# Local attention: each layer's weights in five packs instead of two, loaded at other points, and another order of the work at the stages' beginnings

### Which function is being tuned?

```python
def layer(x, wqkv, qs, ks, wo, g, b, w1, b1, w2, b2):     # x: 512 tokens x 128 per core
    h = shift_tokens(x)                                   # upper 64 features come from the token before
    q, k, v = split(h @ wqkv, 3)                          # 128 x 3*1024 (l0ffn), 128 x 3*512 (l1ffn)
    q, k = rotate(l2norm(q) * qs), rotate(l2norm(k) * ks)
    o = local_attention(q, k, v)                          # own window and the one before
    x = x + o @ wo
    h = layernorm(shift_tokens(x)) * g + b
    a, gate = split(h @ w1 + b1, 2)
    return x + (a * gelu(gate)) @ w2 + b2
```

### What was edited?

The two packs per layer become five: `q`, `k`, `v`, `out` (`wo`) and `mlp` (`w1`, `w2`, biases). In `l0ffn` pack `q`, `k` or `v` of layer `l` is issued behind the shifted values of item `4(l-1)`, `4(l-1)+1` or `4(l-1)+2`; it waits for the split of the same third of the layer before. At a stage's beginning ScalarE and VectorE split only the first third ahead of the first item's input, VectorE clears the padding column of `hT`, GpSimd fills in another order, and the waits for its fills (now five) move behind the first input (VectorE) and ahead of the first scores (TensorE); ScalarE's is gone.

```diff
-    return (("wqkv", 3 * inner),), (
-        ("wo", inner // P * D), ("w1", 2 * HID), ("w2", HC * D), ("cols", 2 + 2 * HC))
+    return ((("q", inner),), (("k", inner),), (("v", inner),), (("wo", inner // P * D),),
+            (("w1", 2 * HID), ("w2", HC * D), ("cols", 2 + 2 * HC)))
+LAYER_PACKS = ("q", "k", "v", "out", "mlp")
...
-    "l0ffn": dict(first=(("l0ffn_qkv_1", "l0ffn_split_0"),),
+    "l0ffn": dict(first=(), last=(...
...
+for _l in range(1, DEPTH0):
+    for _t, _k in enumerate("qkv"):
+        LOADS["l0ffn"][NT * (_l - 1) + _t] = ((f"l0ffn_{_k}_{_l}", f"l0ffn_split_{_k}_{_l - 1}"),)
 for _l in range(2, DEPTH0):
-    LOADS["l0ffn"][NT * _l - 5] = ((f"l0ffn_qkv_{_l}", f"l0ffn_split_{_l - 1}"),)
-for _l in range(2, DEPTH0):
-    LOADS["l0ffn"][NT * _l - 1] = ((f"l0ffn_rest_{_l}", f"l0ffn_{_l - 2}"), *LOADS["l0ffn"].get(NT * _l - 1, ()))
+    LOADS["l0ffn"][NT * (_l - 1) + 3] = tuple((f"l0ffn_{_k}_{_l}", f"l0ffn_{_l - 2}") for _k in ("out", "mlp"))
...
     def pool(eng):
...
-        nc.gpsimd.memset(hT[:, :, 0:1].bitcast(F32), 0.0).then_inc(filled, 1)
+        tables(0)
+        nc.gpsimd.memset(least[:, :, :], 1e-24).then_inc(filled, 1)
         nc.gpsimd.tensor_copy(mask[:, :, :], mask_f).then_inc(filled, 1)
         nc.gpsimd.memset(kT[:, :, 0:WIN], 0.0).then_inc(filled, 1)
-        tables(0)
-        nc.gpsimd.memset(least[:, :, :], 1e-24).then_inc(filled, 1)
+        nc.gpsimd.memset(hid[:, :, HC - 1, :], 1.0).then_inc(filled, 1)
         nc.gpsimd.memset(vs[:, :, :], 0.0).then_inc(filled, 1)
-        nc.gpsimd.memset(hid[:, :, HC - 1, :], 1.0).then_inc(filled, 1)
...
     def act(eng):
...
-            eng.wait_ge(*loaded(f"qkv_{l}"))
+            eng.wait_ge(*loaded(f"{LAYER_PACKS[x]}_{l}"))
...
         def keep_normed(i):
+            if begins(i):
+                eng.wait_ge(*loaded(f"mlp_{i // NT}"))
...
-        for x in range(3):
-            upper_part(0, x)
-        eng.wait_ge(filled, FILLED)
+        upper_part(0, 0)
         for p in range(ITEMS + 3):
             if exists(p):
                 keep_input(p)
+            if p == 0:
+                upper_part(0, 1)
+                upper_part(0, 2)
...
     def dve(eng):
...
-        for x in range(3):
-            lower_part(0, x)
-        eng.wait_ge(filled, FILLED)
+        nc.vector.memset(hT[64:P, :, 0:1].bitcast(F32), 0.0).then_inc(*V("pad"))
+        lower_part(0, 0)
...
             if exists(p):
                 rest_of_input(p)
+            if p == 0:
+                lower_part(0, 1)
+                lower_part(0, 2)
+                eng.wait_ge(filled, FILLED)
...
     def pe(eng):
...
-                eng.wait_ge(*loaded(f"rest_{i // NT}"))
+                eng.wait_ge(*loaded(f"out_{i // NT}"))
...
-        eng.wait_ge(filled, FILLED)
...
             if exists(p - 1):
+                if p == 1:
+                    eng.wait_ge(filled, FILLED)
                 scores(p - 1)
```

More of the change, by code:

```diff
@@ L109 @@
     for _l in range(_depth):
-        PACKS[f"{_name}_qkv_{_l}"], PACKS[f"{_name}_rest_{_l}"] = local_fields(_heads)
+        for _k, _fields in zip(LAYER_PACKS, local_fields(_heads)):
+            PACKS[f"{_name}_{_k}_{_l}"] = _fields
 def width(pack):
     return sum(n for _, n in PACKS[pack])
[L120 to L127, removed]
+PLACE = {}
+def in_a_row(*packs):
+    at = 0
+    for pack in packs:
+        PLACE[pack] = at
+        at += width(pack)
+in_a_row(*(f"l0ffn_{k}_0" for k in LAYER_PACKS), "l0ffn_out_1", "l0ffn_mlp_1", "l0ffn")
+for _l in range(1, DEPTH0):
+    for _k in LAYER_PACKS:
+        PLACE[f"l0ffn_{_k}_{_l}"] = PLACE[f"l0ffn_{_k}_{_l % 2 if _k in ('out', 'mlp') else 0}"]
@@ L128 @@
+in_a_row(*(f"l1ffn_{k}_{l}" for l in range(DEPTH1) for k in LAYER_PACKS), "l1ffn")
+in_a_row("l2ffn", "l3attn", "l3ffn")
 WEIGHTS = max(PLACE[n] + width(n) for n in PLACE)
 LOADS = {
-    "start": (("l0attn", None), ("l0ffn", None), ("l0ffn_qkv_0", None), ("l0ffn_rest_0", None), ("l0ffn_rest_1", None)),
-    "l0ffn": dict(first=(("l0ffn_qkv_1", "l0ffn_split_0"),),
-                  last=(("l1attn", "l0ffn_projected"), ("l1ffn", "l0ffn"),
-                        *((f"l1ffn_{k}_{l}", "l0ffn") for l in range(DEPTH1) for k in ("qkv", "rest")))),
+    "start": (("l0attn", None), ("l0ffn", None), *((f"l0ffn_{k}_0", None) for k in LAYER_PACKS), ("l0ffn_out_1", None),
+              ("l0ffn_mlp_1", None)),
+    "l0ffn": dict(first=(), last=(("l1attn", "l0ffn_projected"), ("l1ffn", "l0ffn"),
+                                  *((f"l1ffn_{k}_{l}", "l0ffn") for l in range(DEPTH1) for k in LAYER_PACKS))),
@@ L713, in local_layers @@
     for l in range(DEPTH):
-        f = {n: C.part(f"{name}_{k}_{l}", n) for k in ("qkv", "rest") for n, _ in PACKS[f"{name}_{k}_{l}"]}
+        f = {n: C.part(f"{name}_{k}_{l}", n) for k in LAYER_PACKS for n, _ in PACKS[f"{name}_{k}_{l}"]}
         f["wo"] = f["wo"].rearrange("p (c n) -> p c n", c=CH)
@@ L740, in local_layers @@
     filled = nc.alloc_semaphore(f"{name}_filled")
-    FILLED = 6
+    FILLED = 5
     moved = [nc.alloc_semaphore(f"{name}_values_moved_{a}") for a in range(2)]
@@ L848, in upper_part @@
         def upper_part(l, x):
-            eng.wait_ge(*loaded(f"qkv_{l}"))
-            nc.scalar.activation(upper[:, l % 2, thirds(x)], layers[l]["wqkv"][:, thirds(x)], ACT.Copy).then_inc(*A(l, "upper", x))
+            eng.wait_ge(*loaded(f"{LAYER_PACKS[x]}_{l}"))
+            nc.scalar.activation(upper[:, l % 2, thirds(x)], layers[l][LAYER_PACKS[x]], ACT.Copy).then_inc(*A(l, "upper", x))
         def keep_input(i):
@@ L941, in lower_part @@
             eng.wait_ge(*A.at(l, "upper", x))
-            nc.vector.tensor_tensor(lower[:, l % 2, thirds(x)], layers[l]["wqkv"][:, thirds(x)],
+            nc.vector.tensor_tensor(lower[:, l % 2, thirds(x)], layers[l][LAYER_PACKS[x]],
                                     upper[:, l % 2, thirds(x)].bitcast(F32), ALU.subtract).then_inc(*V(l, "split", x))
@@ L1227, in local_layers @@
         C.ends[f"{name}_{l}"] = V.at(NT * l + NT - 1, "y")
-        C.ends[f"{name}_split_{l}"] = V.at(l, "split", 2)
+        for x, n in enumerate(LAYER_PACKS[:3]):
+            C.ends[f"{name}_split_{n}_{l}"] = V.at(l, "split", x)
     C.ends[f"{name}_projected"] = PE.at(ITEMS - 1, "qkv", 2)
@@ L2278, in lay_out @@
             wqkv, qs, ks, wo, lg, lb, w1, b1, w2, b2 = (a[block + n][l] for n in names)
-            f[f"{name}_qkv_{l}"] = dict(wqkv=wqkv)
-            f[f"{name}_rest_{l}"] = dict(wo=by_chunk(wo), w1=w1, w2=by_chunk(np.concatenate([w2, b2[None]])), cols=columns(
+            for n, w in zip("qkv", np.split(wqkv, 3, 1)):
+                f[f"{name}_{n}_{l}"] = {n: w}
+            f[f"{name}_out_{l}"] = dict(wo=by_chunk(wo))
+            f[f"{name}_mlp_{l}"] = dict(w1=w1, w2=by_chunk(np.concatenate([w2, b2[None]])), cols=columns(
                 lg, lb, *chunks_of(b1[:HID]), *chunks_of(b1[HID:])))
```

### What does the profiler show before the change?

The page is one execution under the profiler, slowest core; times in us unless marked ns, Lnnn a source line. Parts: engine busy times, 40 slices in busy tenths (PEclk is TensorE's granted clock), DMA queues, the critical chain, the costliest instruction groups (busy, mean ns, idle before and its releaser), DMA issues. The chain is left out here.

```text
span 1189.7 us, 27506 instructions; the slowest of 8 cores (1169.0 to 1189.7 us)
## 1 busy us (share of the span) xinstructions
PE 922.2 (78%) x11457; PEld 734.5 (62%) x11457; DVE 803.8 (68%) x1637; ACT 606.6 (51%) x1376; POOL 595.0 (50%) x646
## 2 busy tenths in 40 slices
PE   6897658788788797987987699578978866867643
PEld 4675446677677676876876556456766655646532
DVE  3565368688688688687772454469844587588766
ACT  1543346677587676676774166348853511221131
POOL 2343167677677587576771045267731333466000
PEclk8899779899899899899996699869987987979875
DMA  7000101210300303111101300000124000000000
GB/s 246 2 1 1 53 14 38 73 33 21 116 27 24 118 20 107 36 38 56 33 21 59 144 1 1 1 14 19 24 79 175 1 0 1 1 1 1 1 0 9
DMA packets 9308, 47.78 MB, mean 40 GB/s; under 512 B 1312, under 2 KB 2336, under 8 KB 6752
## 3 DMA queue, kind: packets, MB, share of 16 engines
q1 hardware_dynamic: 9184, 46.02, 11.7%
HBM read 32.12 MB, written 0.26 MB: 27 GB/s over the span
## 5 line engine op out<-in xcount | busy, mean ns | idle before, releaser
L789 POOL TENSOR_TENSOR l0ffn_rotated<-l0ffn_rotated,l0ffn_r 128x1024 f32<-128x1024 f32 x48 | 113.8, 2370 | 56.9 <-DVE l0ffn_r L966 56.9
L1083 PE MATMUL ps<-l0ffn_wqkv_upper,l0ffn_hT 128*128 128x512 f32 x288 | 100.7, 432 | 27.1 <-DVE l0ffn_values L1000 12.0
L878 ACT ACTIVATE l0ffn_pr<-ps,l0ffn_negmax 128x64 f32<-128x64 f32 x384 | 81.1, 361 | 65.1 <-DVE l0ffn_negmax L987 65.1
L795 POOL TENSOR_TENSOR l0ffn_rotated<-l0ffn_rotated,l0ffn_rn 128x1024 f32<-128x1024 f32 x48 | 106.0, 2208 | 3.3
L1083 PEld LDWEIGHTS ps<-l0ffn_wqkv_upper,l0ffn_hT 128*128 128x128 f32 x288 | 51.5, 198 | 39.7 <-DVE l0ffn_values L1000 15.6
L1108 PE MATMUL ps<-l0ffn_kT,l0ffn_qT 64*32 64x64 f32 x3072 | 42.6, 233 | 38.9 <-issue 38.9
L1108 PEld LDWEIGHTS ps<-l0ffn_kT,l0ffn_qT 64*32 64x32 f32 x3072 | 35.0, 109 | 52.5 <-issue 52.5
L1143 PE MATMUL ps<-weights,l0ffn_aoT 128*128 128x128 f32 x384 | 61.1, 321 | 6.8 <-issue 5.6
L862 ACT ACTIVATE l0ffn_squares<-ps 128x1024 f32<-128x1024 f32 x48 | 49.1, 1022 | 32.0 <-PE ps L1083 32.0
L958 DVE TENSOR_TENSOR l0ffn_rotated<-ps,l0ffn_tables_scaled 128x1024 f32<-128x1024 f32 x48 | 58.4, 1217 | 9.6 <-ACT l0ffn_squares L862 8.8
L300 PE MATMUL ps<-ones,ident 128*128 128x128 f32 x288 | 45.7, 334 | 23.5 <-DVE bn_st L247 23.5
(11 more groups left out here) (478 smaller groups left out, 2826.8 us busy)
## 6 DMA issues: line engine op xcount, KB each, us to landing
weights<-in_l0ffn_qkv SPq DMA_DIRECT2D x6, 1536.0 KB, 11.9
l0ffn_values_shifted<-l0ffn_values SPq DMA_DIRECT2D x24, 384.0 KB, 3.5
weights<-in_l0ffn_rest SPq DMA_DIRECT2D x6, 1049.0 KB, 8.8
l0ffn_values_shifted<-l0ffn_values SPq DMA_DIRECT2D x18, 128.0 KB, 3.4
weights<-in_l2ffn SPq DMA_DIRECT2D x1, 2288.0 KB, 8.4
weights<-in_l3attn SPq DMA_DIRECT2D x1, 2209.0 KB, 13.3
l2attn_weights<-in_l2attn SPq DMA_DIRECT2D x1, 1990.0 KB, 9.0
l1ffn_values_shifted<-l1ffn_values SPq DMA_DIRECT2D x14, 128.0 KB, 2.3
```

The lines of the kernel that those rows point to most:

```text
L789: nc.gpsimd.tensor_tensor(rq[:, i % 2, x], rq[:, i % 2, x], r2[:, x], ALU.add).then_inc(*G(i, "rot", x))
L795: nc.gpsimd.tensor_tensor(v, v, rn[:, i % 2, x].unsqueeze(2).to_broadcast([P, H, E]), ALU.mult).then_inc(*G(i, "unit", x))
L878: last = nc.scalar.activation(pr[:, g * SPAN:(g + 1) * SPAN], s[:, g * SPAN:(g + 1) * SPAN], ACT.Exp, bias=nm[:, i % 2, g:g + 1])
L1083: last = nc.tensor.matmul(C.bank((Q, K, VALUES)[x] + hf), hT[:, part, at:at + P], w[:, col:col + 512], start=(k == 0), stop=(k == 2))
```

### How long did it take before?

| what | us |
|---|---|
| time, median of 3 | 1185.56 (1184.0 to 1185.81) |
| the profiled execution's own time | 1191.53 |
| its span on the slowest core | 1189.7 |
| spans of the 8 cores | 1169.0 to 1189.7 |
| PE / DVE busy | 922.2 (78%) / 803.8 (68%) |
| ACT / POOL busy | 606.6 (51%) / 595.0 (50%) |
| DMA, hardware queue | 46.02 MB, 11.7% of 16 engines |

### What was expected?

The prediction took waits at the two stages' beginnings to hold up one pipeline behind them, and ScalarE's waits for weights to cost time in the loop: -8.2 + 4 = -4.2 us, so about 1181 us, range 1174 to 1190 us.

### What happened to the run time?

New time over old: 0.994, so faster.

The changed kernel takes 1181.66 us (median of 20 runs) against 1190.19 us before (median of 20): the ratio is 0.994, with a 95% interval of 0.9916 to 0.9963, so 7.1 us (4.4 to 10.0 us) less. The profiled execution took 1182.58 us, and its slowest core's span is 1180.8 us.

A forecast was written before the change was run, and what follows sets the result against it.

The forecast's parts named there:

- The beginnings, -8.2 us: Start of both local-attention stages: TensorE's transposition no longer waits for GpSimd's last fill; about 5 us and 3.2 us sooner.
- the 1.4 us: First local stage's beginning: VectorE's split of one third of the weights, forecast as 4.22 / 3, before the input's rest.
- The loop, +4 us: First stage's loop: late k and v weights cost 0 to 0.8 us in each of ten rounds, 0 to 8 us, likely 4.
- q is in time: First stage's loop: q has one transfer less ahead and over 5 us of room, so it costs nothing.
- the landing: First stage's loop: 512 KB lands in about 3.8 us, up to 4.7 us behind shifted values; ScalarE waits 1.4 to 2.3 us.
- that slack: First stage's loop: ScalarE's exponentials have 1.46 us of slack behind the maximum, read in one round.
- The way to a slower kernel: First stage's loop: packs land some 6 us after issue, ten rounds lose 2 us each, 1197 us; chance of slower 0.20.
- the loads at 303 us: Loads in the kernel before that landed late, in 13.5 us; the prediction's example for packs landing late.

### Why was the prediction right?

The main cause of the measured 7.1 us is the new order at the beginnings of the two local-attention stages. With that order alone, and the weights loaded as before, the kernel took 0.9903 of the time before (11.5 us less, 8.1 to 15.0); with the five packs alone, and the old order, it took 1.0018 (2.1 us more, and no difference within the interval). In the traces the first beginning is shorter by 6.0 us and the second by 3.5 us, 9.5 us together. (A beginning is the time from VectorE's first split of the weights to the first reduction to maxima; the loop of the first stage is what follows, in rounds of one item each.)

The prediction was -8.2 us for the beginnings and +4 us for the loop, -4.2 us in all, and it named 1181 us. That the kernel took 1181.66 us is luck in part: the prediction started from a median of three executions, 1185.56 us, which lies 4.6 us under the median of all twenty, and it forecast 4.2 us less where 7.1 us came.

**The beginnings, -8.2 us: the mechanism was right, the size 1.3 us too small.** The prediction read that TensorE's first transposition sat idle until GpSimd's last fill, and that past this wait VectorE's split was next in line. Both were so. With the wait moved but all three thirds still split first, only 3.1 and 2.0 us of the 6.0 and 3.5 us came. The first third took 1.73 us and not the 1.4 us that the prediction took as a third of 4.22 us: next to it GpSimd scaled its tables, while the other two thirds took 2.36 us, 1.18 us each. This agrees with the Trainium skill, "SBUF — State Buffer", section "Who interferes with whom": a VectorE instruction with two SBUF inputs contends with a GpSimd instruction that reads SBUF. The loss was made good behind it. From the split to VectorE's first cosines 11.28 us became 6.54 us on the profiled core (4.7 us). The rest came in round 1, where TensorE's granted clock was 1.00 from 152.6 to 159.2 us; before, it was 0.50 until 164.9 us. The first two products of the next projection took 0.74 us in place of 1.22 us.

**The loop, +4 us: two steps missed, one each way.** The prediction said that the packs of k and v (the weights of keys and values) land after ScalarE wants them, in ten rounds, and that q is in time. The trace shows 10 such waits, 26.0 us in sum, and one for q of 1.2 us in the first layer. The first step that failed is the landing: 3.8 to 4.7 us were forecast for 512 KB, and it took 5.2 to 5.3 us behind the shifted values, so a wait was 2.6 us on average and not 1.4 to 2.3 us. (Issued 2 us later, apart from those transfers, the same packs landed in 3.9 and 4.2 us.) By the Trainium skill, "DMA: Bandwidth & Descriptors", section "Anatomy of one DMA", 2.0 us and the bytes at 436 GB/s, an estimate gives 3.2 us for such a pack; that formula is for another issuing path, and no run here is that short. Less the 1.46 us of slack that the prediction read in one round, ten waits of 2.6 us would cost 11 us.

The second step that failed is that slack: it was larger than the one read in that round. Over the ten rounds the exponentials started 4.2 us behind their maxima in sum, against 0.35 us before (means of 8 cores), so only 3.8 us of the 26.0 us got past it. In those rounds the slack before was 17.4 us in sum, not ten times 1.46 us. On top of it TensorE stopped longer in the scores of the same rounds, 11.7 us in sum against 6.8 us, and held the maxima up while ScalarE waited. That reading leaves some 4 of the 26.0 us; no run tried it by itself. That two sizes were off and the forecast's 4 us came out all the same is luck. The times fit 4 us, but don't fix it: the whole change lies 4.4 us over the beginnings alone and 5.0 us over the variant that issues its packs a round or more sooner, and the packs alone cost 2.1 us, each of them within its scatter.

**What the prediction did not see.** Before, each big load stopped TensorE in the middle of the scores, with no wait that the profile names: 4.2 and 4.5 us in rounds 4 and 8, against at most 1.7 us in the rounds without a load. The change spreads the 1536 KB of q, k and v over three rounds, and those two stops fell to 0.7 and 1.8 us; the stretch from round 3 to round 4 went from 22.6 to 19.7 us. But the stops moved more than they went: in the rounds with k or v they grew by 4.9 us, and over the stage they were 33.5 us before and 32.4 us after. There ScalarE's waits lie as well, and from round 2 to 3 the stretch grew from 20.4 to 22.6 us. In rounds 12, 16 and 20, where both kernels load 1049 KB of other weights, the stops stayed at 3.0 to 3.9 us. Without any load in the loop, the loop took 430.3 us in place of 457.3 us, which shows that the loads cost the kernel some 27 us there, before and after the change.

The way to a slower kernel that the prediction named, packs landing as late as the loads at 303 us did, did not come: they landed in 5.3 us, not 6. How near it lay shows the variant with k and v issued 2 us later: on cores 4 to 7 it had 34.8 us of waits for k and v instead of 26.1, and it took 8.0 us more time (known to about 5 us), which takes all of the change's gain.

### What carries over to other kernels?

At a stage's beginning, let each engine wait for what its next instruction reads, not for all fills, and put ahead of the first input only that part of the preparation which the first product needs: here that gave 6.0 and 3.5 us, about half from the waits and half from the order. Count a load's time from the issue behind the transfers already in the queue, not from the load alone (5.3 against 3.9 us for 512 KB), and issue it a round sooner where its place is free: here that took away all 27 us of waits for weights. An engine's slack read in one round holds for that round; sum it over the rounds that the change touches. When an engine shows idle time with no wait, compare rounds with and without a big transfer before you look for the cause in the engine.

### What did the runs show of the hardware?

- A load of 1.5 MB holds TensorE up although nothing it computes waits for that load: 4.58 us in the middle of the scores in the kernel before, 0.74 us at the same product with the loads left out. Over the stage the idle time went from 33.5 to 18.0 us. As far as the traces show, it waits for its own instructions. The profile page has 91 transfers and 1.49 MB of the queue "instruction", 16.4 KB each. In the kernel before, each of the 161 stops of over 0.3 us in the scores, on all 8 cores, ended 2.2 to 3.0 us after one of these transfers began, the short ones like the long ones; without loads so did all 153. In the stop of 4.58 us the transfer began 2.24 us after TensorE had stopped (at 229.70 us, with TensorE idle from 227.46 to 232.04 us); at the same product without loads it began 1.6 us ahead of the stop (at 216.71 us, with TensorE idle from 218.32 us). So with the load this transfer came 3.8 us later against TensorE's work, and the two stops differ by 3.8 us (4.58 and 0.74). The profile doesn't say which engine's program a transfer carries, nor how the transfers share the DMA engines. The Trainium skill, "Runtime: NRT & Kernel Launch", section "Instruction fetch mechanics", says that an engine's sequencer refills its program by DMA in blocks of 16 KiB, and the trace's 16.4 KB agree.
- The stop costs more than itself. In the stretch behind it the granted clock was 0.90 on the profiled core and 1.00 without loads, and the 16 products right behind the stop took 3.78 us instead of 2.05 us: TensorE was at 1.2 GHz for a while after 4.58 us of idleness.
- Without the loads the idle time in the scores was 15.5 us less and the loop 27 us shorter. The other 11.5 us are read as TensorE's clock, with 42 us at 1.2 GHz in the loop before and 8 us without loads; no run varied the clock by itself.
